# A two-layer graph kernel: the subjects' low bits go to the adjT stage, ScalarE checks every adjacency tile as it loads, GpSimd squares x

## What was changed

The subjects' low bits are kept in the adjT stage in place of `x_agg`, and are loaded once the last adjT tile has been copied and checked, ahead of layer one's row writes. ScalarE checks all eleven adjT tiles as they load, where before it checked seven and came back to the last four after layer one. The squares of x move from ScalarE to GpSimd, as an elementwise sum of squares that VectorE reduces once; the first `finish` waits for them. The powers-of-two bit table is loaded ready made; GpSimd built it before. GpSimd takes the low halves of x2 ahead of the pair keys. All six `agg_low` copies stand ahead of `count` and `number`. The filter starts two steps later, and each part of the edge chain follows eight steps later. The weights for q and k wait for the last `hits`.

```diff
-FILTER_AT = [13 + (6 * j) // 5 for j in range(UN)]
-SUMS_AT = (38, 40)
-AT = [4, 8, 11, 22, 24, 28, 40, 48]
+FILTER_AT = [15 + (6 * j) // 5 for j in range(UN)]
+SUMS_AT = 39
+AT = [12, 16, 19, 30, 32, 36, 48, 56]
...
-        sub_low = x_agg[:, 0:E // 2].bitcast(F16)
+        sub_low = stage[:, 0:E // 2].bitcast(F16)
...
+        eye16 = bits16[:, 0, :]
+        sq_sum, sq_tile = ze[:, 0, :], ze[:, 1, :]
...
-                    sp.dma_start(eye16[:, :], eye).then_inc(pairs_in, 16)
+                    sp.dma_start(bits16[:, :, :], bits.rearrange("p (q n) -> p q n", n=P)).then_inc(pairs_in, 16)
...
+            sp.wait_ge(a16_ok, KT)
+            sp.wait_ge(adj_checked, KT)
+            for n in range(E // OC):
+                sp.dma_start(sub_low[:, n * OC:(n + 1) * OC],
+                             low_bits[0:1, n * OC:(n + 1) * OC].to_broadcast([P, OC])).then_inc(low_in[n], 16)
             for i in range(KT):
-                if i == KT - 1:
-                    sp.wait_ge(l0_ps, KT)
-                    for n in range(E // OC):
-                        sp.dma_start(sub_low[:, n * OC:(n + 1) * OC],
-                                     low_bits[0:1, n * OC:(n + 1) * OC].to_broadcast([P, OC])).then_inc(low_in[n], 16)
                 sp.wait_ge(zrow_ok, i + 1)
...
-            sp.wait_ge(a16_ok, KT)
-            sp.wait_ge(adj_checked, KT)
+            sp.wait_ge(hit_ok, UN)
             sp.dma_start(wqk[:, 0, :, :], wqT.rearrange("(t p) n -> p t n", p=P)).then_inc(wqk_in, 16)
...
+            def squares(k):
+                r = krows(k)
+                pool.wait_ge(x_in[k % XIN], x_count(k))
+                to = sq_sum if k == 0 else sq_tile
+                link(g.tensor_tensor(to[0:r, :], x32[0:r, k, :], x32[0:r, k, :], ALU.mult))
+                if k:
+                    last = g.tensor_tensor(sq_sum[0:r, :], sq_sum[0:r, :], sq_tile[0:r, :], ALU.add)
+                    if k < KT - 1:
+                        link(last)
+                    else:
+                        last.then_inc(squares_ok, 1)
...
+            for k in range(KT):
+                squares(k)
+            for i in range(KT):
+                r = krows(i)
+                pool.wait_ge(x2_hi, i + 1)
+                g.tensor_tensor(x216[0:r, 1, i, :], x2[0:r, i, :], x216[0:r, 0, i, :], ALU.subtract).then_inc(x2_lo, 1)
             pool.wait_ge(pairs_in, 32)
-            for q in range(KT):
-                last = g.tensor_scalar(bits16[:, q, :], eye16[:, :], float(2 ** q), None, ALU.mult)
-            last.then_inc(bits_ok, 1)
...
-            for k in range(KT - STAGES):
+            for k in range(KT):
                 check_adj(k)
-            act.wait_ge(adj_checked, KT - STAGES)
-            for k in range(KT):
-                r = krows(k)
-                act.wait_ge(x_in[k % XIN], x_count(k))
-                link(s.activation(square[0:r, 0:D], x32[0:r, k, :], ACT.Square, accum_out=x_sq[0:r, k:k + 1]))
...
-            for k in range(KT - STAGES, KT):
-                check_adj(k)
...
                 act.wait_ge(agg_ps, n + 1)
                 if n == 0:
-                    act.wait_ge(hit_ok, UN)
                     did.wait(act)
...
             def finish(i):
                 r = krows(i)
+                if i == 0:
+                    dve.wait_ge(squares_ok, 1)
                 dve.wait_ge(sd_ok, i + 1)
...
+            for n in range(6):
+                agg_low(n)
             count()
-            agg_low(0)
             number()
-            for n in range(1, 6):
-                agg_low(n)
...
-                        if step == SUMS_AT[0]:
+                        if step == SUMS_AT:
                             union(0, EC - UC // EP)
-                        if step == SUMS_AT[1]:
                             union(EC - UC // EP, EC).then_inc(union_ps, 1)
```

More of the change, by code:

```diff
@@ L535, with fast_path @@
 PER2 = 3
-def fast_path(nc, block, sems, flag, x, adj, adjT, diag, pairs, pairs_c, wqT, bq, wkT, bk, wT, b, eye, const32, const16,
+def fast_path(nc, block, sems, flag, x, adj, adjT, diag, pairs, pairs_c, wqT, bq, wkT, bk, wT, b, bits, const32, const16,
               zrows, low_bits, out):
@@ L594, in fast_path @@
         adj_off = sb("adj_off", [P, KT])
-        x_sq = sb("x_sq", [P, KT])
         seen = sb("seen", [P, 8])
@@ L622, in fast_path @@
         pos16 = sb("pos16", [EP, CAND], F16)
-        eye16 = sb("eye16", [P, P], F16)
         slot = sb("slot", [P, 3])
@@ L716, in fast_path @@
         low_ok = sem("low_ok")
-        bits_ok = sem("bits_ok")
+        squares_ok = sem("squares_ok")
         keys_ok = sem("keys_ok")
@@ L930, in _ @@
             g.tensor_scalar(shift_i[:, :], half_e[:, :], -2.0 ** 23, 127 * 2.0 ** 23, ALU.mult, ALU.add).then_inc(keys_ok, 1)
[L932 to L935, removed]
             pool.wait_ge(look_ok, 1)
@@ L1143, in _ @@
             for t, value in ((quarter, -0.25), (one1, -1.0), (eps26, EPS * (XS / YS) ** 2),
-                             (eps1, EPS), (epsy, EPS * YS ** 2), (adj_off, 0.0), (x_sq, 0.0), (seen, 0.0),
+                             (eps1, EPS), (epsy, EPS * YS ** 2), (adj_off, 0.0), (seen, 0.0),
                              (deg, 0.0)):
@@ L1291, in _ @@
             candidates()
+            did.did(v.tensor_reduce(seen[:, 1:2], sq_sum, AX.X, ALU.max))
             dve.wait_ge(const_in, 32)
@@ L1437, in limits @@
                 did.did(v.tensor_reduce(seen[:, 0:1], adj_off[:, :], AX.X, ALU.add))
-                did.did(v.tensor_reduce(seen[:, 1:2], x_sq[:, :], AX.X, ALU.max))
                 link(v.tensor_reduce(seen[:, 3:4], deg[:, :], AX.X, ALU.max))
@@ L1529, in hash_rows @@
             def hash_rows():
-                pe.wait_ge(bits_ok, 1)
+                pe.wait_ge(pairs_in, 32)
                 pe.wait_ge(off16_ok, 2)
@@ L1760, in shape_constants, with build @@
     return c32, c16
-def build(nc, x, adj, pairs, pairs_c, bq, bk, b, diag, xT, adjT, wqT, wkT, wT, eye, const32, const16, x2d, zrows, low_bits,
+def build(nc, x, adj, pairs, pairs_c, bq, bk, b, diag, xT, adjT, wqT, wkT, wT, bits, const32, const16, x2d, zrows, low_bits,
           out):
@@ L1768, in build @@
         flag_ready, out_landed = fast_path(nc, block, sems, flag, x, adj, adjT, diag, pairs, pairs_c, wqT, bq, wkT, bk, wT, b,
-                                           eye, const32, const16, zrows, low_bits, out)
+                                           bits, const32, const16, zrows, low_bits, out)
         general_path(nc, block, sems, flag, flag_ready, out_landed, x, xT, adj, adjT, pairs, wqT, bq, wkT, bk, wT, b,
@@ L1789 @@
     given["const32"], given["const16"] = shape_constants()
-    given["eye"] = _np.eye(P, dtype=_np.float16)
+    given["bits"] = _np.concatenate([2.0 ** q * _np.eye(P) for q in range(KT)], 1).astype(_np.float16)
     arrays, aps = {}, {}
```

## What the kernel has to compute

```python
x = layernorm(x + attention_part(x, adj, pair_index, Wq, bq, Wk, bk))   # x: 1354 x 512
x = layernorm(x + relu((adj @ x) @ W.T + b))                            # adj: 1354 x 1354, zeros and ones

def attention_part(x, adj, pair_index, ...):
    sub, obj = pair_index[:, 0], pair_index[:, 1]                # 10000 pairs, below 1500
    att = per-head dot products of (x[sub] @ Wq.T + bq) and (x[obj] @ Wk.T + bk)   # 8 heads of 64
    scores = zeros; scores[:, sub, obj] = att; -inf where adj is 0; 1e-07 on the diagonal
    return softmax(scores).sum(heads) / 8 @ x
```

## The kernel as it stood

| | |
|---|---|
| median of 3 runs | 203.9 us |
| profiled execution, its own time | 203.54 us |
| its span | 201.7 us |
| TensorE (PE) busy | 173.3 us, 86% |
| VectorE (DVE) busy | 133.6 us, 66% |
| ScalarE (ACT) busy | 96.1 us, 48% |
| GpSimd (POOL) busy | 74.1 us, 37% |

### Profiler output for the unedited kernel

The page is one execution under the profiler, slowest core; times in us unless marked ns, Lnnn a source line. Parts: engine busy times, 40 slices in busy tenths (PEclk is TensorE's granted clock), DMA queues, the critical chain, the costliest instruction groups (busy, mean ns, idle before and its releaser), DMA issues.

```text
span 201.7 us, 2682 instructions
## 1 busy us (share of the span) xinstructions
PE 173.3 (86%) x913; PEld 86.0 (43%) x913; DVE 133.6 (66%) x342; ACT 96.1 (48%) x156; POOL 74.1 (37%) x78
## 2 busy tenths in 40 slices
PE   7559999999999946999996058989999999999970
PEld 2224434345445412338653013469445543444460
DVE  2479999959999936893470028823577917589872
ACT  5679999545774489980005001020146114449732
POOL 5999999402454440000067600510000004545700
PEclk9979999999999996999699559999999999999998
DMA  5999998893331269173001100260000000022414
GB/s 176 295 414 370 358 334 214 351 389 73 127 136 53 105 185 367 39 281 138 3 0 1 1 0 0 89 206 2 0 0 5 0 0 0 0 107 104 159 68 126
DMA packets 11740, 26.62 MB, mean 132 GB/s; under 512 B 2706, under 2 KB 3167, under 8 KB 11723
## 3 DMA queue, kind: packets, MB, share of 16 engines
q1 hardware_dynamic: 11082, 24.91, 34.9%
q0 software_dynamic: 640, 1.50, 3.3%
HBM read 20.79 MB, written 5.61 MB: 131 GB/s over the span
## 4 chain that ended last, share of the span: by engine, by line
PE 41%; DVE 30%; DMA 9%; issue 9%; POOL 5%; SPq 2%; ACT 1%; DVEq 0%; POOLq 0%; ACTq 0%
PE f_psum L1553 13%; PE f_psum L1680 12%; POOL f_looked L939 5%; DVE f_st L1252 4%; DVE f_a L1187 4%; DVE f_z L1279 4%; PE f_psum L1648 4%; DMA f_stage<-in_adjT 3%; DVE f_tx L1174 3%; PE f_psum L1497 3%; DMA f_x_agg<-low_bits 2%; PE f_psum L1579 2%; PE f_psum L1586 2%; DVE f_scratch L1212 2%; DVE f_x_agg L1156 2%
## 5 line engine op out<-in xcount | busy, mean ns | idle before, releaser
L1553 PE MATMUL f_psum<-f_a,f_x 128*128 128x512 f16 (+3 forms) x264 | 59.5, 371 | 9.0 <-DVE f_x_agg L1303 9.0
L1497 PE MATMUL f_psum<-f_x_agg,f_a 128*128 128x512 f16 (+3 forms) x242 | 55.3, 387 | 4.8 <-DVE f_a L1187 4.6
L1553 PEld LDWEIGHTS f_psum<-f_a,f_x 128*128 128x128 f16 (+1 forms) x264 | 26.0, 101 | 35.5 <-DVE f_x_agg L1303 9.3
L1497 PEld LDWEIGHTS f_psum<-f_x_agg,f_a 128*128 128x128 f16 (+3 forms) x242 | 23.8, 101 | 35.8 <-DVE f_a L1187 7.6
L960 POOL TENSOR_TENSOR f_x<-f_x,f_scratch 128x512 f32<-128x512 f32 (+1 forms) x11 | 14.0, 1279 | 45.8 <-ACT f_scratch L1097 45.8
L1680 PE MATMUL f_psum<-f_w,f_x_agg 128*128 128x512 f16 x120 | 27.5, 379 | 0.0
L1049 ACT ACTIVATE f_x_agg<-f_psum 128x512 f16<-128x512 f32 (+1 forms) x12 | 6.0, 553 | 41.9 <-PE f_psum L1553 41.9
L935 POOL TENSOR_TENSOR f_x<-f_x 128x512 f16<-128x512 f32 (+1 forms) x11 | 12.7, 1159 | 24.4 <-ACT f_x L1018 24.4
L939 POOL DMA_INDIRECT f_looked<-in_adj,f_look_i x8 | 10.4, 1298 | 29.7 <-DVE f_look_i L1233 27.6
L1212 DVE SCALAR_TENSOR_TENSOR f_scratch<-f_x_agg,f_c,f_psum 128x500 f16<-128x500 f16 x20 | 13.9, 732 | 6.0 <-DMA f_x_agg<-low_bits 3.9
L1680 PEld LDWEIGHTS f_psum<-f_w,f_x_agg 128*128 128x128 f16 x120 | 11.8, 98 | 13.8
(11 more groups left out here) (246 smaller groups left out, 223.0 us busy)
## 6 DMA issues: line engine op xcount, KB each, us to landing
f_stage<-in_adjT SPq DMA_DIRECT2D x9, 677.0 KB, 6.4
zrows<-f_z SPq DMA_DIRECT2D x10, 258.0 KB, 2.4
f_x<-in_x SPq DMA_DIRECT2D x10, 256.0 KB, 6.5
out<-f_stage SPq DMA_DIRECT2D x10, 256.0 KB, 2.0
f_scratch<-low_bits SPq DMA_DIRECT2D x4, 625.0 KB, 8.3
f_x_agg<-low_bits SPq DMA_DIRECT2D x4, 625.0 KB, 6.9
f_shared<-in_wT SPq DMA_DIRECT2D x1, 1024.0 KB, 12.5
f_stage<-in_wqT SPq DMA_DIRECT2D x1, 1024.0 KB, 5.3
```

The costliest lines, as they stand in the source:

```text
L1497: last = mm(psum[0:m, L0_BANK[i], :], a16[0:r, k, i * P:i * P + m], x16[0:r, h, k, :], start=(k == 0 and h == 0), stop=(k == KT - 1 and h ...
L1553: last = mm(psum[:, A_BANK[n % 6], 0:w], x216[0:r, h, k, t * P:(t + 1) * P], a16[0:r, k, c0:c0 + w], start=(k == 0 and h == 0), stop=(k == ...
```

## On the chip

Run time went up by 1.7%.

The changed kernel takes 207.12 us (median of 4 runs, 206.58 to 208.12); the kernel before takes 203.93 us in the same comparison (median of 4 runs, 203.6 to 206.81). The ratio is 1.0168, with a 95% interval of 1.0111 to 1.0224: slower, by 1.1 to 2.2%. Some executions ran at a lower granted clock and took longer, and the ratios leave these out. The profiled execution has a span of 204.8 us, against 201.7 us.

The account below looks back on a forecast made before the run. The prediction took TensorE's two idle stops, 4.5 and 9.0 us, and the half clock after them as the time to win: 4.5 + 6 + 3 = 13.5 us at most, less 2 us. It stated 192.0 us, range 188.5 to 196.5.

Parts of the forecast that it names:

- The gains: Between load phase and closing tiles: 4.5 us, 6 us and 3 us of clock, 13.5 us at most.
- the wait for the lookups: TensorE's 9.0 us stop from 109 us: copies moved ahead allow 24 matmuls, 5.2 us; about 3 us stay idle.
- TensorE's wait at the filter: Third filter matmul, from 71 us: loading the low bits some 25 us early removes the 4.5 us stop.
- the eight matmuls behind them: After the lookups' stop: 3.35 us where the next eight take 1.75 us, about 1.6 us of half clock.
- the early load of the low bits: Into the adjT stage after the last tile: wins 4.5 us and about 1.5 us of half clock behind it.
- the price of GpSimd's work: Load phase: 21 operations of about 1.16 us, 24 us or more, must end before VectorE overwrites x at about 46 us.
- The term that was 2 us: Deduction from the gains, after listing ScalarE's checks, GpSimd's squares and the wider bit table: 2 us.
- The slow case that the prediction named: VectorE stretches squares to some 2.6 us, ending near 67 us; first finish waits about 20 us: some 211 us; slower 0.04.
- ScalarE's eleven checks of adj: Load phase: two passes at 1.42 us each, ending before ScalarE's first share at 43 us; just fits.
- The bit table: Load phase: the wider table adds about 0.3 MB, some 0.8 us, to a full DMA phase.
- The keys: On following the low halves, they end at about 90 us, near when they are needed.
- its expectation: Forecast for the changed kernel without GpSimd's squares: about 191.5 us, 207.1 minus 15.5.

## Looking back

### Why the prediction was wrong

The main cause: GpSimd's squares of x, 21 two-input operations of 128x512 float32 put beside the load phase, hold VectorE up while they run. TensorE waits for VectorE's casts there (17.4 us in all, 4.6 us before), and VectorE's round of four operations per tile grew from 2.85 to 6.33 us, so the load phase ended 15.9 us later. With the squares taken out and all else of the change kept, the round was 2.49 us, the load phase ended within 0.3 us of the kernel before, and the kernel took 195.45 us; with the same operations on a private tile it took 207.82 us on the same chip, and with half the columns in each operation 197.87 us, in one run each.

- **The gains came out near the forecast, in part by luck.** At most 13.5 us were forecast behind the load phase, and 12.8 us were measured by landmarks: 5.7 us up to the candidates (6 forecast, as the low bits are there when the filter begins), and 7.1 us from there to the correction (7.6 forecast, as TensorE works on in the wait for the lookups). TensorE's wait at the filter fell from 4.5 to 0.3 us. At the lookups 2.2 us of the 9.0 us were left, where about 3 were forecast, and the eight matmuls behind them went from 3.35 us to 1.75 us. But these gains hold with the late load phase. With the squares taken out and the load phase back at its old length only 8.0 us were won behind it: 2.6 us up to the candidates and 5.5 us from there. TensorE then waited 2.6 us at the filter and 2.9 us at the lookups, and the eight matmuls took 2.54 us. VectorE's norms had waited 2.8 us for a row write, and the forecast gave the early load of the low bits, which stands ahead of these writes in the queue, no price. That the load delayed the write is argued and not tested by itself.
- **The step that failed** is the price of GpSimd's work. The prediction costed it as a deadline alone: the squares must end before VectorE overwrites x at about 46 us, with 2 us off in all for this, the checks and the bit table (its terms then give 192.4 us, where it states 192.0 us). They ended at 45.7 us, and nothing ever waited for their end; the first norm came later still, at 59.7 us. What was left out is that the two engines do not run beside each other here: one GpSimd operation went by for each of VectorE's four, and added 0.96 us to it at 512 columns and 0.475 us at 256. The term that was 2 us measured 15.9 us, and nearly all of it went with the squares.
- **The slow case that the prediction named** had the right engines and the wrong direction: VectorE was to stretch each GpSimd operation to 2.6 us, and its first norm to wait some 20 us for the last. The squares took a mean of 1.27 us and their sums 1.71 us, where 1.16 us were costed; it was VectorE whose operations grew most, its cast from 0.95 to 1.70 us, and nothing waited for the last square.
- **The trace of before misled on this point.** GpSimd was busy about 95% of the load phase then too, 4.58 to 4.87 us of each 5 us from 10 to 30 us, and VectorE's round was only 2.85 us. But those operations were short, 128 columns of fp16 or 80 to 160 of float32. The busy share did not tell how long VectorE would be kept out; in these runs the columns of each operation did.
- **ScalarE's eleven checks of adj did fit.** Without the squares its last check began at 39.34 us, and it was still idle 0.87 us ahead of its first share of the norms at 43.19 us, waiting for VectorE. The bit table cost nothing to be seen: with it, and without the squares, the last cast started at 34.84 us, ahead of the 37.47 us of the kernel before. The keys ended at 100.6 us, ahead of the first candidate operation at 108.6 us.

The Trainium skill, "SBUF — State Buffer", section "Who interferes with whom", says that VectorE and GpSimd share one pair of SBUF ports as an exclusive lock for a whole instruction: a VectorE operation that reads two SBUF tensors, or a cast, copy or tensor_scalar in a mode of two ports, and a GpSimd operation that reads SBUF shut each other out. The traces agree where they can show it: two of VectorE's four operations read two SBUF tensors and the others are a cast and a tensor_scalar, and each grew by 0.85 to 1.09 us over the round without squares; each engine's operations alternate with the other's; and the data are not what matters. VectorE's filter comparison, with one SBUF and one PSUM input, took 731 ns beside GpSimd's later work and 732 ns in the kernel before, where GpSimd was idle, and no more than 735 ns beside two GpSimd operations of 512 columns and two inputs (88.40 to 90.67 us), as that section of the Trainium skill would have it.

The sum bears this out: 21 operations of 0.96 us are 20.2 us, an estimate, and VectorE's last cast began 18.2 us later with the squares than without them (53.07 and 34.84 us).

What stays open: the 4 us by which the kernel without squares missed its expectation lie behind the load phase, where TensorE waits at the filter and runs at a lower granted clock after it. The wait of 2.8 us for a row write behind the early low-bits load fits them, but the load was not moved in a run.

### What to carry to other kernels

When elementwise work moves to GpSimd beside a VectorE that sets the pace, count what each GpSimd operation adds to VectorE's time, whether or not anything waits for its result; here that is 0.96 us for 512 float32 columns of two inputs, beside casts, tensor_scalars and operations of two SBUF inputs. Look at which of VectorE's operations take two SBUF inputs, or are casts and tensor_scalars, and put GpSimd's long operations where VectorE reads PSUM or is idle. ScalarE did the same squares for about 4 us net, a third of GpSimd's price. And when a load moves ahead in a queue, ask what stands behind it.

### What the runs showed of the hardware

GpSimd's short operations of before had their price too: with GpSimd idle, in the kernel without squares, VectorE's round is 2.49 us, and with the bit table beside it 2.85 us. And the alternation is regular: beside the squares the round was 6.33 us tile after tile (casts at 11.52, 17.85, 24.17, 30.50 and 36.81 us), one GpSimd operation to one of VectorE's, and a round was 2.49 us again behind the last square.
